# Transposes of attention scores as two row tiles of 64 queries, in a four-layer transformer kernel

**Profile.** How to read it: one execution, slowest core, us unless ns; L and a number is a source line. 1 busy time by engine, 2 the same in 40 slices (tenths; PEclk the granted TensorE clock), 3 DMA queues, 4 the chain that set the end, 5 groups by cost and what they waited for, 6 DMA issues and landing times.

```text
span 840.2 us, 21925 instructions
## 1 busy us (share of the span) xinstructions
PE 770.5 (92%) x9000; PEld 634.5 (76%) x9000; DVE 495.5 (59%) x874; ACT 428.3 (51%) x828; POOL 341.7 (41%) x565
## 2 busy tenths in 40 slices
PE   4987898899999999999999999999999998888885
PEld 3876677687877887887887877877887877766764
DVE  4589586655656665665544445344434456888771
ACT  2365456556445444547456435444455455555653
POOL 4245523779778777867320200110102213342321
PEclk9899899999999999999999999999999999999999
DMA  8500000000000020000020000000000000000000
GB/s 322 224 4 2 2 2 2 1 2 2 2 2 2 3 102 2 2 2 2 2 101 1 2 2 2 1 2 2 2 1 2 1 2 2 2 2 2 2 14 13
DMA packets 5665, 17.57 MB, mean 21 GB/s; under 512 B 1472, under 2 KB 3776, under 8 KB 4800
## 3 DMA queue, kind: packets, MB, share of 16 engines
q1 hardware_dynamic: 5568, 16.18, 5.3%
HBM read 15.65 MB, written 0.52 MB: 19 GB/s over the span
## 4 chain that ended last, share of the span: by engine, by line
PE 57%; DVE 26%; POOL 6%; issue 6%; ACT 5%; DMA 0%; ACTq 0%; SPq 0%; POOLq 0%; DVEq 0%
DVE top L812 12%; PE ps L1153 8%; PE ps L1096 7%; PE ps L1132 6%; PE ps L1097 6%; DVE shifted L821 5%; DVE o L833 5%; PE ps L955 4%; PE ps L1009 4%; PE ps L1032 3%; PE ps L973 3%; PE ps L964 3%; PE ps L1045 3%; PE ps L1116 2%; PE ps L999 2%
## 5 line engine op out<-in xcount | busy, mean ns | idle before, releaser
L629 ACT ACTIVATE probsT<-ps 128x512 f32<-128x512 f32 x256 | 139.7, 595 | 214.5 <-PE ps L1009 214.3
L812 DVE TENSOR_REDUCE top<-ps 128x8 f32<-128x1024 f32 x128 | 155.8, 1217 | 139.7 <-PE ps L973 77.6
L821 DVE TENSOR_TENSOR shifted<-ps,top 128x1024 f32<-128x1024 f32 x128 | 156.0, 1218 | 2.2
L1009 PE MATMUL ps<-small_sb,shifted 128*128 128x128 f32 x1024 | 145.5, 287 | 0.0
L514 POOL TENSOR_TENSOR var_eps<-mean_var,epsilon 128x2 f32<-128x2 f32 x48 | 9.4, 195 | 297.8 <-DVE mean_var L771 296.7
L1009 PEld LDWEIGHTS ps<-small_sb,shifted 128*128 128x128 f32 x1024 | 114.5, 145 | 18.2 <-issue 13.8
L569 POOL TENSOR_TENSOR qk<-unrotated,small_sb 128x512 f32<-128x512 f32 x64 | 80.5, 1278 | 47.4 <-ACT unrotated L702 47.4
L886 DVE TENSOR_TENSOR xs<-ps,xs 128x256 f32<-128x256 f32 x48 | 20.3, 423 | 113.1 <-PE ps L1153 95.6
L584 POOL TENSOR_SCALAR unrotated<-k,small_sb,zero 128x256 f32<-128x256 f32 x64 | 34.6, 555 | 122.4 <-ACT k L719 122.4
L1096 PE MATMUL ps<-hT,wide_w 128*128 128x256 f32 x256 | 80.1, 394 | 4.2 <-DVE o L833 1.2
L575 POOL TENSOR_TENSOR qk<-by_cos,qk 128x512 f32<-128x512 f32 x64 | 79.9, 1270 | 0.0
(11 more groups left out here) (108 smaller groups left out, 1279.2 us busy)
## 6 DMA issues: line engine op xcount, KB each, us to landing
wide_w<-weights_dram SPq DMA_DIRECT2D x4, 2048.0 KB, 8.0
w_sb<-weights_dram SPq DMA_DIRECT2D x3, 512.0 KB, 11.8
wide_w<-mod_w_dram SPq DMA_DIRECT2D x1, 1408.0 KB, 10.7
small_sb<-small_dram SPq DMA_DIRECT2D x1, 1233.5 KB, 7.7
w_sb<-weights_dram SPq DMA_DIRECT2D x4, 256.0 KB, 11.1
w_sb<-weights_dram SPq DMA_DIRECT2D x1, 768.0 KB, 13.2
xs<-x_dram SPq DMA_DIRECT2D x4, 128.0 KB, 3.4
out_dram<-xs SPq DMA_DIRECT2D x4, 128.0 KB, 1.8
```

Of the source, the lines that this page charges most:

```text
L629: nc.scalar.activation(probsT[k % 2][:, 4 * half:4 * half + 4, :], ring(("turned", n, half)).rearrange("p (j n) -> p j n", n=P), ACT.Exp, ...
L812: nc.vector.tensor_reduce(top[k % 2][:].rearrange("p (h b) -> p h b", b=NB), score_blocks(), AX.X, ALU.max).then_inc(top_ready, 1)
L821: nc.vector.tensor_tensor(shifted[k % 2][:].rearrange("p (h b) m -> p h b m", b=NB), score_blocks(), top[k % 2][:].rearrange("p (h b) -> p ...
L1009: last = nc.tensor.transpose(dst[:, j * P:(j + 1) * P], shifted[k % 2][:, 4 * half + j, :], ident)
```

**Starting point.**

| what | value |
|---|---|
| time, median of 3 runs | 840.43 us (835.09 to 845.48) |
| time of the profiled execution | 841.96 us, span 840.2 us |
| TensorE matmul / weight load busy | 770.5 us (92%) / 634.5 us (76%) |
| VectorE / ScalarE / GpSimd busy | 495.5 us (59%) / 428.3 us (51%) / 341.7 us (41%) |
| granted TensorE clock | 0.986 of full speed |
| chain that ended last, by engine | PE 57%, DVE 26%, POOL 6%, issue 6%, ACT 5% |
| the chain by line, its head | DVE top L812 12%, PE L1153 8%, PE L1096 7%, PE L1132 6% |
| the transposes of shifted scores on the chain | PE L1009 4% |
| transposes of shifted scores, L1009 | 1024, 145.5 us busy, median 273 ns of one |
| exponents, L629 | 256, 139.7 us busy, 595 ns each |

**Reference program.**

```
def _attn(q, k, v):                     # per layer: H = 16, HD = 8 or 64
    scores = jnp.einsum('bhnd,bhmd->bhnm', q, k) * HD ** (-0.5)
    p = jax.nn.softmax(scores, axis=-1)
    o = jnp.einsum('bhnm,bhmd->bhnd', p, v)
```

**Change tried.** Before, a quad's eight blocks were transposed one after the other, each with all 128 queries as the rows of the stationary operand; four blocks filled one PSUM bank, and ScalarE took the exponent of each bank as soon as its four blocks were there. After, each block is transposed in two halves of 64 queries, which use rows 0 to 63 and 64 to 127 of TensorE and alternate. The first halves of all eight blocks fill one bank, the second halves the other. So the exponents, still two instructions of 128x512, wait for all sixteen transposes, and write to every second run of 64 columns of the probabilities. One semaphore step per quad stands for the two of before, and both banks are awaited ahead of the first transpose.

```diff
             def exponents(n):
                 k, i = QUAD_NO[n], QUAD[n][0]
+                act.wait_ge(turned_ready, k + 1)
+                if k >= 2:
+
+                    act.wait_ge(heads_ready, k - 1)
                 for half in range(2):
-                    act.wait_ge(turned_ready, 2 * k + half + 1)
-                    if half == 0 and k >= 2:
-
-                        act.wait_ge(heads_ready, k - 1)
-                    nc.scalar.activation(probsT[k % 2][:, 4 * half:4 * half + 4, :],
-                                         ring(("turned", n, half)).rearrange("p (j n) -> p j n", n=P), ACT.Exp,
+                    nc.scalar.activation(probsT[k % 2][:, :, HALF * half:HALF * half + HALF],
+                                         ring(("turned", n, half)).rearrange("p (j n) -> p j n", n=HALF), ACT.Exp,
                                          scale=float(HEAD[layer_of(i)]) ** -0.5).then_inc(probs_ready, 1)
...
-                    dve.wait_ge(turned_ready, 2 * (k - 2) + 2)
+                    dve.wait_ge(turned_ready, k - 1)
...
             def turn(n):
                 k = QUAD_NO[n]
                 pe.wait_ge(shifted_ready, k + 1)
-                for half in range(2):
-                    dst = await_place(("turned", n, half))
-                    for j in range(4):
-                        last = nc.tensor.transpose(dst[:, j * P:(j + 1) * P], shifted[k % 2][:, 4 * half + j, :], ident)
-                    last.then_inc(turned_ready, 1)
+
+                dst = [await_place(("turned", n, half)) for half in range(2)]
+                for j in range(8):
+                    for half in range(2):
+                        rows = slice(HALF * half, HALF * half + HALF)
+                        last = nc.tensor.transpose(dst[half][:, j * HALF:(j + 1) * HALF], shifted[k % 2][rows, j, :],
+                                                   ident[rows, rows])
+                last.then_inc(turned_ready, 1)
```

**Effect.** Run time went up by 0.54%.

| | before | after |
|---|---|---|
| median time of 20 runs each | 840.37 us | 845.16 us |
| ratio after / before | | 1.0054 (95% interval 1.0037 to 1.0071) |
| span of the profiled execution, granted clock | 840.2 us, 0.986 | 842.1 us, 0.98 |
| TensorE matmul busy | 770.5 us | 738.7 us |
| half TensorE clock in the profiled span | 23.9 us | 34.1 us |

The last line is summed from windows of half a microsecond: full clock is 2.4 GHz, half is 1.2. TensorE lost 32 us of busy time, and the kernel became 4.8 us slower.

The account below looks back on a forecast made before the run. TensorE was taken as busy 92% of the span but seldom held up at the transposes. A sixth of 35 us of added time, about 5 us, was counted as exposed and nothing gained: 845 us, range 830 to 862.

Parts of the forecast that it names:

- 5 us of exposed cost: Over the whole kernel: a sixth of the 35 us of added transpose and tiling time was counted as exposed.
- loading 128 stationary columns sets the pace: In the transposes: each still loads 128 columns, so eight pairs need 1.09 to 1.16 us, at worst 9 us over the kernel.
- the 117 ns of 8-column matmuls: Evidence for the transposes' load time: 24 matmuls with only 8 moving columns took 2.8 us, 117 ns each.
- the tiles do run side by side: In the transposes: two row tiles load side by side, as 16 score instructions of 64 rows came 58 ns apart, 117 a pair.
- transposes twice as quick would bring perhaps 20 us: In the transposes: if half the rows load in half the time, about 0.4 us saved per group where TensorE is not waiting, 820 us.
- The extra change of tiling: Per group of heads: one more change of tiling at 0.20 us of idle, 26 us if all exposed, most of it not.
- The later exponents: On ScalarE: exponents wait for all transposes and start about half a microsecond later, but ScalarE idles 0.59 us before its next copy.

**Why the prediction was right in its time, and wrong in two of its reasons.**

**The time.** 845 us was forecast, with 830 to 862, and 845.16 us was measured, a ratio of 1.0054. The sum behind it was 5 us of exposed cost and nothing gained. That the number came out is luck: at full clock the change cost 0.1 us in the profiled pair, and the measured 4.8 us come from TensorE's clock, a term that the sum did not have.

**The transposes were mis-priced.** The prediction held that loading 128 stationary columns sets the pace, at 117 ns, so that sixteen row-tile transposes would take 1.09 to 1.16 us per quad like the eight full ones. They took 0.71 us. The step that failed was to take the 117 ns of 8-column matmuls for the load of a transpose. With the same transposes done one tile after the other they were 52 ns apart, which includes a load of 128 columns each, and 32 ns apart when the tiles alternate. That the tiles do run side by side held. The Trainium skill ("TensorE: Matmul & The Clock Gate", section "LDWEIGHTS") gives a load as columns / 1.2 ns, whatever the rows, 107 ns for 128 columns; the 52 ns here disagree for a transpose of 64 rows. The Trainium skill ("TensorE: Matmul & The Clock Gate", Part 3) says that a load overlaps a running matmul only if the row groups differ; the step from 52 to 32 ns by alternating agrees.

**That the time saved on TensorE would matter was wrong too, and this is why the error did no harm.** The prediction said that transposes twice as quick would bring perhaps 20 us. They became 0.38 us quicker per quad, 51 us less busy time for the transposes in all (32 us less for TensorE), and brought nothing, because the work behind them waits for VectorE. TensorE's waits for the division, which frees the next PSUM banks, nearly all of them in wide slots, rose from 1.7 us to 29.9 us in total, and the wide slots kept their length to 0.01 us. With the change in wide quads alone the ratio was 0.9991 (0.9966 to 1.0015). In narrow slots the next scores often wait for VectorE's subtraction (28 waits in the changed kernel); those waits rose from 22.0 to 27.5 us. The largest waits for these releasers (total us, times, longest us), before and in the changed kernel:

```profile
PE ps L955 <- DVE shifted L821: 22.0, 29, 1.7
...
PE ps L1096 <- DVE o L833: 1.2, 7, 0.2
```

```profile
PE ps L955 <- DVE shifted L821: 27.5, 28, 1.6
PE ps L1099 <- DVE o L833: 17.9, 38, 0.6
PE ps L1074 <- DVE o L833: 11.0, 24, 0.7
```

**The extra change of tiling was too dear.** TensorE changes its division into row tiles once more per quad; this was put at 0.2 us, 26 us if all exposed. In a narrow slot of the changed kernel the last of the sixteen transposes is due 15 x 32 ns = 0.49 us after the first, at 123.65 us, and the next kind of work starts at 123.81 us, 0.16 us later. In that slot before, the last of eight is due 7 x 117 ns = 0.82 us after 123.44 us, and the next kind starts 0.11 us later, at 124.37 us. So the extra change took about 0.05 us here, a quarter of what was put down, and slots at full clock grew by 0.06 us at most.

**The later exponents were priced at nothing, in part rightly.** They were to start half a microsecond later within ScalarE's slack. Since the transposes are shorter, they start only 0.06 us later relative to them. But there is no slack in narrow slots with an output projection, whose input is copied behind the exponents: each of those slots is 0.06 us longer, 0.7 us over the 13 at full clock, which three other slots, 0.2 us shorter each, nearly make up. When full transposes were kept and only the exponents joined, so that they started 0.44 us later, each of those slots grew by 0.42 to 0.44 us and the kernel took 854.06 us, a ratio of 1.0159, of which about 10 us are there at an equal granted clock. The slack read in one wide slot did not hold for the others.

**What the 4.8 us are.** The main cause of the measured slowdown is more time at half TensorE clock: 34.1 us against 23.9 us in the profiled runs, and a mean granted clock of 0.979 in 20 runs of the changed kernel, against 0.988 in 51 runs of the kernel before. The prediction did not have this term at all. Two findings carry it. Slot by slot, what both kernels did at full clock differed by 0.1 us in the profiled pair, and by less than 0.1 us against a run that had the change in wide quads alone and so the narrow slots of before; the rest of these differences, 1.8 and 5.2 us, lies in stretches where one of the two ran at half clock. And at an equal mean clock the changed kernel is no slower: at 0.984, the one value that both had, seven runs of before took 840.79 to 842.66 us and the one run of the changed kernel 842.05 us. A line through the 71 runs with one offset for the changed kernel gives 6.9 us for each 0.01 of granted clock and an offset of -1.0 us (standard error 0.5): 0.0093 of clock is 6.4 us, less 1.0. That leaves 5.4 us, near the measured 4.8, which is against 20 other runs of the kernel before. Less TensorE work alone is enough for a lower clock: with half of the transposes left out of the kernel before, no row tiles and no join, the mean clock was also 0.979 and the time 837.81 us, a ratio of 1.0002, though at an equal clock those runs lie 6.6 us lower.

**What stays open.** Why the clock of the changed kernel falls more often is argued from that run and not settled. With the sixteen transposes done one row tile after the other, TensorE was busy longer with them (135.5 instead of 94.1 us), and the mean clock was lower still, 0.968. That the lost time can be had back through the clock is not shown either. Two versions of the changed kernel with useless transposes in some of the narrow slots had mean granted clocks of 0.987 and 0.985, and ratios of 1.0045 (1.0028 to 1.0063) and 1.0054 (1.0033 to 1.0074), about 3 us more than the kernel before takes at these clocks. In the trace of the second, stretches at half clock still hold 3.7 of 4.4 us: one fall had moved from a slot where TensorE waits anyway to one where it is the path. So the mean clock describes runs of one kernel well, but what a fall costs, 0.81 us in one slot and 1.64 us in another, hangs on what it hits, and the mean doesn't settle that.

**What to carry to other kernels.**

Before speeding up an instruction on a busy engine, look at what the work behind it waits for: 51 us less busy time of the transposes brought nothing where VectorE frees the banks and gives the go. Look for the consumer's queue too: a copy queued behind the exponents made a delay of 0.44 us cost 0.43 us in every output slot, about 0.3 us in five others, and nothing in most. And compare the granted clock of both runs before explaining half a per cent: here leaving out TensorE work went with less clock, 0.979 instead of 0.988. Check the first microseconds by durations, since the clock column showed full clock where the same instructions took twice as long.

**What the runs showed of the hardware that was not expected.**

- Float32 transposes with 64 moving columns and 64 rows are 52 ns apart in one row tile and 32 ns apart in two that alternate; full ones are 117 ns apart.
- More TensorE busy time did not go with more clock. With the two row tiles one after the other, the transposes were busy 135.5 us instead of 94.1, and half clock rose from 34.1 to 61.4 us.
- 126 more transposes in narrow slots went with a mean granted clock of 0.987 instead of 0.979.
- At the start TensorE's instructions took about twice as long as later, until about 22, 25 and 27 us in three traces. Between two of them with the same narrow slots, 836.9 and 840.2 us long, this alone is 1.4 us.
